# Three edits ahead of the first feed-forward: w1's load cut in 112 and 15 partitions and put behind x, quarter 0 routed wholly before quarter 1, and a subtraction moved from GpSimd to VectorE

### What does this kernel compute?

```python
x = x + 0.5 * ffn(layernorm(x))
x = x + attn(layernorm(x))
x = x + 0.5 * ffn(layernorm(x))

def ffn(x, gate_w, w1, b1, w2, b2):          # 8 experts, 128 -> 512 -> 128
    logits = x_flat @ gate_w.T
    probs = softmax(logits)
    topk_probs, topk_idx = top_k(probs, 2)
    hidden = relu(einsum('th,ehf->tef', x_flat, w1) + b1[None])
    all_out = einsum('tef,efh->teh', hidden, w2) + b2[None]
    gathered = take_along_axis(all_out, topk_idx[:, :, None], axis=1)
    y_flat = sum(gathered * topk_probs[:, :, None], axis=1)

def attn(x, ...):                            # 16 heads of depth 8, linear attention
    q, k, v = (two linear maps each); q, k = elu(q) + 1, elu(k) + 1
    S = einsum('bhld,bhle->bhde', k, q)
    out = einsum('bhmd,bhde->bhme', v, S) / (sum(q * k) + eps)
    y = x + out @ Wo + bo
    return gamma * (y - mean) * rsqrt(var + eps) + beta
```

### What does the change do?

SP: the four loads of x and the gate come first. w1's first 127 rows are loaded in two transfers, 112 rows (`FULL`) and 15, and b1's row is a third; they stand behind x. w1's last row, the blank table of quarter 0 and the rest follow as before.

`PLAN`: the jobs X and K of quarter 0 now stand ahead of S, N and X of quarter 1, on every engine.

GpSimd no longer does the subtraction; VectorE does it at the start of job W, with the same waits. GpSimd's `scatter(0)` follows its `split_rows(0)` directly.

```diff
+FULL = 112
...
-        PLAN = [("S", 0), ("N", 0), ("S", 1), ("X", 0), ("N", 1), ("K", 0), ("X", 1), ("W",), ("K", 1), ("L",), ("C", 0), ("C", 1),
+        PLAN = [("S", 0), ("N", 0), ("X", 0), ("K", 0), ("S", 1), ("N", 1), ("X", 1), ("W",), ("K", 1), ("L",), ("C", 0), ("C", 1),
...
             load_x(0)
             load_x(1)
             sp.dma_start(gate_sb[:], gate_w).then_inc(s_gate_in, 16)
-            w1_rows = wraw[:].rearrange("p (e f) -> p e f", e=E)
-            sp.dma_start(w1_rows[0:D - 1], w1[:, 0:D - 1, :].rearrange("e p f -> p e f")).then_inc(s_w1_in, 16)
-            sp.dma_start(w1_rows[D - 1:D], b1.rearrange("(a e) f -> a e f", a=1)).then_inc(s_w1_in, 16)
             load_x(2)
             load_x(3)
+            w1_rows = wraw[:].rearrange("p (e f) -> p e f", e=E)
+            for lo, hi in ((0, FULL), (FULL, D - 1)):
+                sp.dma_start(w1_rows[lo:hi], w1[:, lo:hi, :].rearrange("e p f -> p e f")).then_inc(s_w1_in, 16)
+            sp.dma_start(w1_rows[D - 1:D], b1.rearrange("(a e) f -> a e f", a=1)).then_inc(s_w1_in, 16)
...
-            def less_last():
-                pool.wait_ge(s_w1_in, 32)
-                pool.wait_ge(s_w1_last_in, 16)
-                g.tensor_tensor(wraw[0:D - 1, :], wraw[0:D - 1, :], w1_last[0:D - 1, :], ALU.subtract).then_inc(s_w1_less, 1)
...
             split_rows(0)
-            less_last()
             scatter(0)
...
                 link(v.memset(amax[:], 0.0))
+                dve.wait_ge(s_w1_in, 16 * 3)
+                dve.wait_ge(s_w1_last_in, 16)
+                v.tensor_tensor(wraw[0:D - 1, :], wraw[0:D - 1, :], w1_last[0:D - 1, :], ALU.subtract).then_inc(s_w1_less, 1)
```

More of the change, by code:

```diff
@@ L337, in load_x, with blank @@
                 sp.dma_start(xb(b), A_x[b].rearrange("(p j) h -> p j h", j=J)).then_inc(x_in[b], 16)
+            def blank(q):
+                sp.dma_start(xs_dram[q].rearrange("(p t) c -> p t c", t=NT), xsort[:]).then_inc(blanked[q], 16)
             load_x(0)
@@ L349, in _ @@
             sp.wait_ge(s_blank, 2)
-            def blank(q):
-                sp.dma_start(xs_dram[q].rearrange("(p t) c -> p t c", t=NT), xsort[:]).then_inc(blanked[q], 16)
             blank(0)
```

### What did one profiled run look like?

How to read it: one execution, slowest core, us unless ns; L and a number is a source line. 1 busy time by engine, 2 the same in 40 slices (tenths; PEclk the granted TensorE clock), 3 DMA queues, 4 the chain that set the end, 5 groups by cost and what they waited for, 6 DMA issues and landing times.

```text
span 648.7 us, 13914 instructions
## 1 busy us (share of the span) xinstructions
PE 366.4 (56%) x4927; PEld 341.3 (53%) x4928; DVE 359.4 (55%) x1005; ACT 231.0 (36%) x472; POOL 327.5 (50%) x339
## 2 busy tenths in 40 slices
PE   0300001460079998489898504883088898898940
PEld 0200001450069998388886404773078898798930
DVE  6000019788156555278828798673856754455835
ACT  2200001223035665245652135612163455354520
POOL 6200005178877777755450002477325677777770
PEclk9655555555579999889999856898588999898985
DMA  2000186721191322411030000011401111514135
GB/s 81 26 26 26 47 308 192 296 109 42 46 371 57 138 100 84 180 43 40 34 151 2 1 1 0 27 51 50 171 2 38 47 55 56 212 54 183 50 117 199
DMA packets 20257, 60.17 MB, mean 93 GB/s; under 512 B 6010, under 2 KB 7570, under 8 KB 19018
## 3 DMA queue, kind: packets, MB, share of 16 engines
q1 hardware_dynamic: 11131, 40.77, 17.2%
q0 software_dynamic: 9088, 18.89, 8.0%
HBM read 30.76 MB, written 31.51 MB: 96 GB/s over the span
## 4 chain that ended last, share of the span: by engine, by line
PE 31%; DVE 20%; POOL 18%; SPq 12%; DMA 8%; issue 8%; ACT 2%; POOLq 0%; DVEq 0%; ACTq 0%
POOL xs_dram L492 15%; SPq L344 12%; PE yp L680 7%; PE hp L666 5%; PE hp L668 4%; PE hp L667 4%; PE yp L684 3%; DVE st L1086 3%; DMA yg<-y_dram 3%; DMA x<-in_L_attn_x_dram 2%; DVE x L1338 2%; POOL y_dram L523 2%; PE xTp L658 2%; DVE lnw L1106 2%; DVE hl L1249 1%
## 5 line engine op out<-in xcount | busy, mean ns | idle before, releaser
L523 POOL DMA_INDIRECT y_dram<-yall,kept_numbers x156 | 150.0, 962 | 67.8 <-ACT yall L918 37.3
L1249 DVE SCALAR_TENSOR_TENSOR hl<-hp,hh 128x512 f16<-128x512 f32 x156 | 107.7, 690 | 88.8 <-ACT hh L908 87.8
L492 POOL DMA_INDIRECT xs_dram<-xs,rows x128 | 132.7, 1036 | 38.8 <-issue 34.1
L666 PE MATMUL hp<-xT,w_bytes 128*128 128x128 f16 x624 | 125.7, 226 | 40.0 <-DVE xT L1245 34.8
L908 ACT ACTIVATE hh<-hp 128x512 f16<-128x512 f32 x156 | 93.1, 597 | 132.4 <-PE hp L668 132.3
L668 PE MATMUL hp<-xT,w_bytes 128*128 128x128 f16 x624 | 125.1, 225 | 0.0
L667 PE MATMUL hp<-xT,w_bytes 128*128 128x128 f16 x624 | 125.1, 225 | 0.0
L680 PE MATMUL yp<-w_bytes,hh 128*128 x1248 | 97.9, 223 | 2.2 <-ACT yall L918 2.1
L666 PEld LDWEIGHTS hp<-xT,w_bytes 128*128 x624 | 62.7, 101 | 53.8 <-issue 26.8
L680 PEld LDWEIGHTS yp<-w_bytes,hh 128*128 128x128 f16 x1248 | 78.3, 100 | 3.6 <-ACT yall L918 3.4
L658 PE MATMUL xTp<-ident,xsort 128*128 128x128 f16 x312 | 44.4, 225 | 51.0 <-DMA xsort<-xs_dram 51.0
(11 more groups left out here) (244 smaller groups left out, 613.2 us busy)
## 6 DMA issues: line engine op xcount, KB each, us to landing
xs_dram<-xsort SPq DMA_DIRECT2D x3, 2574.0 KB, 17.0
xsort<-xs_dram SPq DMA_DIRECT2D x8, 792.0 KB
wraw<-y_dram SPq DMA_DIRECT2D x3, 1024.0 KB, 4.9
xs_dram<-xs_dram SPq DMA_DIRECT2D x1, 2574.0 KB
y_dram<-yall,kept_numbers POOLq DMA_INDIRECT x156
xsort<-xs_dram SPq DMA_DIRECT2D x4, 528.0 KB, 3.7
x<-in_L_attn_x_dram SPq DMA_DIRECT2D x4, 512.0 KB, 9.5
yall<-in_L_ffn_w_dram SPq DMA_DIRECT2D x1, 2048.0 KB, 20.4
```

What stands on the lines that cost most here:

```text
L492: g.indirect_dma_start(out=xs_dram[q], out_offset=bass.IndirectOffsetOnAxis(ap=rows[:, q, c:c + 1], axis=0), in_=xs[:, b * J + j, :], in_o ...
L523: g.indirect_dma_start(out=y_dram[q], out_offset=bass.IndirectOffsetOnAxis(ap=kept_numbers[:, q, t:t + 1], axis=0), in_=yall[:, t, :], in_ ...
L666: mm(o, wh, hi, start=True, stop=False)
L1249: v.scalar_tensor_tensor(hl[:, p, :], hp[p][:], 0.0, hh[:, p, :], ALU.max, ALU.subtract).then_inc(s_h_lo, 1)
```

### What were the times without the change?

| | us |
|---|---|
| median of 3 runs | 776.9 |
| span of the profiled execution, first to last instruction | 648.7 |
| difference, outside the span | 128.2 |

### What happened to the run time?

Change in run time: -10.9%.

| | median us | lowest to highest | executions |
|---|---|---|---|
| before | 776.4 | 773.6 to 777.1 | 4 |
| changed | 692.2 | 690.3 to 696.3 | 4 |

The changed kernel takes 0.8915 of the time of before (95% interval 0.8884 to 0.8947), 84.3 us less. The profiled execution of the changed kernel has a span of 688.9 us and a time of 690.6. So here only 1.7 us lie outside the span, where the table of before had 128.2. That gap is the one large thing that the prediction got wrong, though its time was right, and most of the experiments are about it.

A forecast was written before the change was run, and what follows sets the result against it. It took GpSimd's queue as the bound from 126.4 to 276.7 us, its start held up by w1 on one DMA engine. -89.3 + 3.5 + 0.3 = -85.5 turned span 648.7 into 563.2; plus 128.2 gave 691.4 us, range 686 to 699.

The forecast's parts named there:

- The first scatter: GpSimd's start on quarter 0: released at 37.1 instead of 126.4 us, 89.3 us earlier; full clock would be 1.6 better.
- The blank table: On SP's queue behind 8.9 MB at 340 GB/s: lands at about 28 us, 9 us before it is needed.
- Rival 1: The blank table becomes the bound: GpSimd released at 41 to 46 us instead of 37, 695 to 700 us; chance 0.09.
- The subtraction and L1129: VectorE work beside GpSimd's scatters: subtraction adds 3.5 us (bounds 0, 4.5), quarter 1's statistics and eight normalising instructions 0.3.
- the 82.9 us: On VectorE: when the weights' maxima, scales and quarter 1's routing end, ahead of the low parts.
- the sum: Whole kernel: -89.3 first scatter, +3.5 subtraction under scatters, +0.3 small VectorE instructions, together -85.5 us.
- The weights: VectorE's low parts end at 92.3 us, so the feed-forward can start at 90 to 95 us.
- 128.2 us outside the span, which I leave alone: Around the kernel: the median 776.9 holds 128.2 us outside the 648.7 span, added unchanged to the new span of 563.2.
- the first addition: VectorE's first addition, at 276.68 us before: comes at 191.2, with 10 to 18 us of idle time ahead.
- the 11.3 us of slack: VectorE's idle time before its first addition: the feed-forward's 11.3 us to spare against GpSimd's queue, taken to stay.
- as long as it was behind 276.7: Everything after the first addition at 191 lasts as before; a change over 1 us makes that step wrong.

The follow-up runs named there:

- e0_before: The kernel before with no edit, profiled and timed again: 776.1 us.
- e2_unsplit: The changed kernel with w1 in one transfer of 127 partitions again, behind all of x: 755.3 us, ratio 0.9693 to the kernel before.
- e4_sub_on_gpsimd: The changed kernel with the subtraction back on GpSimd, between its split rows and the scatter of quarter 0: 720.9 us, ratio 0.9163 to the kernel before.
- e5_gpsimd_idle: The changed kernel with quarter 1's scatters waiting until all 39 results of quarter 0 are written: 740.2 us, ratio 0.943 to the kernel before.
- the 770.4 execution: The profiled execution of e0_before, the kernel before with no edit: span 770.4 us, time 772.2 us.
- e1: The kernel before with only w1 split into 112 and 15 partitions, at its old place: 702.3 us, ratio 0.9037 to the kernel before.
- e3: The changed kernel with the old order of jobs (the PLAN of before): 694.2 us, ratio 0.8912 to the kernel before.
- g1: The changed kernel again with no edit, six executions: 693.3 us, ratio 0.8928 to the kernel before.
- e6_interleaved: The changed kernel with 8 of quarter 1's scatters ahead of quarter 0's results, 24 between them: 694.8 us, ratio 0.8851 to the kernel before.
- g3_gpsimd_memsets: As e5_gpsimd_idle, but GpSimd fills an unread scratch buffer 55 times during the wait: 740.5 us, one execution.

### Why was the prediction right, and where it was not?

**The first scatter.** Right, -89.2 us for -89.3 (126.41 to 37.20). Its parts too: TensorE fell to 1.2 GHz where it was expected (mean grant 0.88 of 21 to 23 us and 0.50 of 23 to 26 us, 3.56 us for the odd logits for 3.6), and the routing took what it had taken. One bound was missing. The even logits, taken as unchanged at 2.02 us, took 1.95 to 2.04 us in eight of the twelve traces here and 3.58 or 3.59 us in four (e0_before, e2_unsplit, e4_sub_on_gpsimd, e5_gpsimd_idle), with a recorded grant of 1.00 from 21 to 23 us in all four. That can put the first scatter some 2 us later, as in e5_gpsimd_idle, and the recorded grant alone does not tell it.

**The blank table.** It landed at 32.7 for 28, still 4.5 us before GpSimd asked for it, so the margin was half of what I thought. The mean rate of 340 GB/s did not hold for all 8.9 MB: 8.9 MB between the first issue at 0.81 and 32.7 us are some 280 GB/s. Rival 1 was nearer than its row suggested. "DMA: Bandwidth & Descriptors" of the Trainium skill, on why a DMA increments its semaphore by 16, has a rule by which 15 partitions would go to 15 engines. No row here names the engines; nothing was seen to wait for the piece of 240 KB, and w1's last row, issued right behind it, landed at 26.3.

**The subtraction and L1129.** 3.2 us (4.16 less 0.96) for 3.5, at 56.3, inside the 54 to 58 that were named. Under L1129 (44.73 to 46.87) no scatter took longer than 0.96 us: 0 for 0.3. Here "SBUF — State Buffer" of the Trainium skill (who interferes with whom) infers that a VectorE instruction with two SBUF inputs leaves descriptor writing alone, and the 4.16 us scatter under the 4.42 us subtraction speaks against it; the lock-out by a tensor_scalar that it allows for was not seen in these eight.

**A wait that I had not seen.** GpSimd waited 1.33 us for quarter 1's row numbers (83.66), which were written by 83.58. They come 46.4 us after GpSimd's start on quarter 0, where they came 28.0 us after it before (154.42 less 126.41): quarter 1's statistics, its normalising and the subtraction now stand in between. The working had the 82.9 us at which this routing ends, but never held it against the end of the first 32 scatters. From the first scatter to the copy behind the 64th the sum said +3.8 us and the trace says +3.7 (94.47 for 90.76): the 64 scatters took 72.5 for 70.1 us in all, the wait 1.3, and a stalled second scatter of before (1.94 us) is gone. That the two agree so well is in part chance, since the sum had neither of the last two.

**The weights.** The low parts end at 93.65 for 92.3, the first products follow at 94.0, within the 90 to 95.

**What failed: "128.2 us outside the span, which I leave alone", and with it all that I said of the time between the scatters and the first addition.** I took the gap between the median (776.9) and the span of one profiled execution (648.7) for a fixed cost around the kernel. It is inside: every later execution has its time 1.7 to 1.8 us above its span. The trace I argued from shows an execution whose engines ran on beside GpSimd's indirect DMAs, and the timed ones do not. So the first addition did not come at 191.2 with 10 to 18 us of idle time ahead of it, but at 232.27 without any; the 11.3 us of slack of the earlier trace rows do not exist in a timed execution, and the rest "as long as it was behind 276.7" was wrong by 84.6 us against the old trace (456.6 for 372.0) and by 4.2 against the new one (452.4).

**Why the number was right all the same.** In the timed executions the feed-forward gets going when GpSimd's 64 scatters are over: results resume at 222.6 after 216.9, and at 138.7 after 131.7. The end of the scatters moved by 85.2 us, so everything behind moved by as much, for another reason than the one I gave (I had GpSimd's queue as the bound because the results wait in it). With the hold-up known, the same sum would have stood, -85.5. Part of this is luck: with an edit that changes what stands beside the scatters, as e4_sub_on_gpsimd does, the same method missed by over 20 us.

**The last 4 us.** Against the 770.4 execution the gain is 85.8 at the first addition, 83.8 at the third number copy and 81.5 at the end. From the second number copy to the end, single executions take 472.3 (before), 472.6, 476.3, 478.0 and 480.0 (e1, changed, e2, e3), and 479.4 (g1, no edit): the two of the changed kernel itself are 3.1 apart. I can't assign these 4 us to the change, nor exclude it.

**What stays open.** By what resource an indirect DMA of GpSimd holds up TensorE, ScalarE and VectorE was not found; and why the one execution of 648.7 us was free of it. That such executions can occur is shown by one trace, without a time of its own. One difference between the packed traces bears on this. Up to 140 us that trace and the one of 770.4 us hold the same number of semaphore updates, 549. From 145 to 165 us, where VectorE's waits begin, the free execution holds 317 and the held one 70; in all they are 7307 and 4554 of one program, and the ten other traces hold 4316 to 4917. So wherever there is a hold-up, a part of the updates is missing from the record. A rival is therefore left untested: that the recording of an execution has a share in the hold-up. Each of the 41 timed executions of before whose span is known was recorded, and no run here is known to have been timed without it.

### What carries over to other kernels?

Look at the number of partitions of every large load: 127 of them went at 26 GB/s and blocked all that was queued behind; cut in 112 and 15 they left no such wait, and that alone is worth some 75 of the 84 us here. Before a sum is made against a trace, its span has to be held against a timed execution's; a gap of 128 us in 777 was time inside the span that this trace didn't show, and a second profiled execution showed it. And with rows of indirect DMAs on GpSimd, ask which engine must do something while they run: a small copy that falls behind their start can wait for their end.

### What did the runs show of the hardware?

- **The other engines are held up beside GpSimd's indirect DMAs**, in all recorded executions but one. Beside an unbroken row of them (0.96 us each, 0.30 apart), quarter 0's feed-forward made two results in 38 us (changed kernel) and TensorE was busy for 2.15 of 23 us (e0_before); with one result scatter a tile it took 2.0 us a tile (36 tiles from 138.65 to 211.00), with two indirect DMAs a tile 3.3 (e6_interleaved), with GpSimd idle 1.6 (e5_gpsimd_idle), in memsets 1.75 (g3_gpsimd_memsets). "SBUF — State Buffer" of the Trainium skill has TensorE and ScalarE wait on nobody, as a rule on memory ports; the 29.1 us of ScalarE in e4_sub_on_gpsimd show a wait of some kind, which need not be one for a port.
- **The granted clock in these stretches.** It was 0.55 (changed, 102 to 128 us) and 0.50 (e0_before, 192 to 215), where TensorE was busy for 18% and 9%, against 1.00 with GpSimd idle (e5_gpsimd_idle, 105 to 160), where it was busy for 97%.
- **A large GpSimd subtraction stops VectorE whole.** One 128x16 instruction of 0.17 us took 8.79 us under the 8.85 us subtraction (e1_split_only), and one of 128x128, 0.23 us in the changed kernel, took 5.34 us in e4_sub_on_gpsimd. The other way round, one scatter of 0.96 us took 4.16 under the same subtraction on VectorE: 3.2 us lost in place of 8.6 (8.79 less 0.17).
- **SP stands at small transfers.** With w1 in 127 partitions it stood 78.4 us at a 16 KB load behind it, and in the changed kernel 22.1 us at b2, behind the 8.9 MB and w2.
